# First attention: steps in every second unit, the feed-forward's last in the next pass, late first products of each half, and the key mix's shifted part on VectorE

### What is the reference?

```python
x = x + attn_a(layernorm(x))   # 16 heads of 8; low-rank keys and values; scores * exp(-0.0001*|i-j|); softmax
x = x + ffn(layernorm(x))
x = x + attn_b(layernorm(x))   # 16 query heads, one shared key/value head, rotary, causal
x = x + ffn(layernorm(x))

def ffn(x):                    # x_prev is x shifted by one token
    xr = mu_r * x + (1 - mu_r) * x_prev
    xk = mu_k * x + (1 - mu_k) * x_prev
    r = sigmoid(xr @ W_r.T)
    k = square(relu(xk @ W_k.T))
    return r * (k @ W_v.T)
```

### What does the change do?

Only passes of the first attention from job 1 on are touched. Their steps move to units 0, 2, 4, 6, 8, 10, 11, 12 and 14. The last product of the feed-forward (`ffn_v`, as `late_ffn_v`) moves from unit 15 to unit 0 of the next pass, for job 7 into the first pass of the second attention, and with it the gating on VectorE and the addition on GpSimd. Units 2 and 10, whose products are the first of a half, run no products; units 3 and 11 run two sets. The shifted part of the key mix, `part_k`, is computed by VectorE right behind the copy of `post_xt`, not by GpSimd, and VectorE's other work is reordered.

```diff
@@ -98,12 +98,10 @@
     if n == 0:
         return [(u, name, BOTH) for u, name in ((2, "pre_xt"), (3, "q"), (4, "k"), (7, "norms"), (9, "v"))]
     if kind_of(n) == "A":
-        steps = [(0, "pre_xt", BOTH)] if n == 1 else []
-        steps += whole(1, "q")
-        steps += [(4, "wo", BOTH)] + (whole(5, "v") + whole(7, "k") if nxt == "A" else whole(5, "kv"))
-        return steps + [(9, "norms", BOTH),
-                        (10, "post_xt", BOTH), *whole(12, "ffn_k"), (14, "ffn_r", BOTH), (15, "ffn_v", BOTH)]
-    steps = []
+        steps = whole(0, "pre_xt" if n == 1 else "late_ffn_v") + whole(2, "q") + whole(4, "wo")
+        steps += whole(6, "v") + whole(8, "k") if nxt == "A" else whole(6, "kv")
+        return steps + whole(10, "post_xt") + whole(11, "norms") + whole(12, "ffn_k") + whole(14, "ffn_r")
+    steps = whole(0, "late_ffn_v") if n == B else []
     if nxt:
         steps += [(1, "q", BOTH)]
     steps += [(3, "wo", BOTH)]
@@ -272,6 +270,8 @@
             return banks[name][h][:, 0:HALF]
 
         def copied(n, name):
+            if name == "ffn_v" and kind_of(n) == "A":
+                return AUX_AT[n + 1, "late_ffn_v"] + 1
             return AUX_AT[n, name] + 1
 
         def act_empties(n, name):
@@ -734,6 +734,8 @@
 
             for n in range(JOBS):
                 nxt = next_kind(n)
+                if 1 < n <= B:
+                    add_gated(n - 1)
                 if n and n + 2 < JOBS:
                     next_inputs(n)
                 if nxt == "A":
@@ -748,7 +750,6 @@
                     split(n, KP, "k")
                     split(n, KM, "k")
                     if n:
-                        scale_previous(pool, n, 0)
                         scale_previous(pool, n, 1)
                     square(n + 1)
                 elif nxt:
@@ -761,7 +762,7 @@
                     square(n + 1)
                 if n == 0:
                     next_inputs(n)
-                if n:
+                if n >= B:
                     add_gated(n)
             for h in range(2):
                 tiles = slice(2 * h, 2 * h + 2)
@@ -885,6 +886,8 @@
                         pe.wait_ge(mixed_r, n)
                     elif name == "ffn_v":
                         pe.wait_ge(k_acted, n)
+                    elif name == "late_ffn_v":
+                        pe.wait_ge(k_acted, n - 1)
                 if name == "pre_xt":
                     for t, c in tiles:
                         last = pe.transpose(aux[:, c], ln["pre"]["normed"][:, t, :], ident)
@@ -920,7 +923,7 @@
                 elif name == "ffn_r":
                     for t, c in tiles:
                         last = pe.matmul(aux[:, c], mix_r[:, c], w["w_r"], start=True, stop=True)
-                elif name == "ffn_v":
+                elif name in ("ffn_v", "late_ffn_v"):
                     for t, c in tiles:
                         last = pe.matmul(aux[:, c], act_k[:, c], w_v_half[:], start=True, stop=True)
                 if 1 in halves:
@@ -1053,11 +1056,15 @@
                     steps = [(name, halves) for at, name, halves in aux_steps(n) if at == u]
                     if kind_of(n) == "A":
 
+
+                        late, caught_up = u % 8 == 2, u % 8 == 3
                         scores_a(n, u, 0)
-                        if steps:
+                        if caught_up:
+                            behind(g - 1)
+                        elif steps and not late:
                             behind(g)
                         scores_a(n, u, 1)
-                        if not steps:
+                        if caught_up or not (steps or late):
                             behind(g)
                     else:
                         scores_b(n, u)
@@ -1316,63 +1323,64 @@
                     diagonal(n, u, 0)
                     if u == 0:
                         pre_sums(n, range(2))
-                    if u == 1:
-                        pre_sums(n, range(2, TILES))
-                        ln_variance("pre", n + 3)
-                    if u == 2:
-                        scale_o(n - 1, 1)
+                    if u == 1 and n > 1:
+                        gate_ffn(n - 1)
                     if u == 3:
+                        turn_o(n - 1)
+                    if u == 4:
                         fold(QP, n, "q") if nxt == "A" else swap_q(n)
                     if u == 5:
                         post_sums(n, range(2))
                     if u == 6:
                         ln_variance("post", n)
                     if u == 9 and nxt == "A":
-                        fold(KM, n, "k")
+                        fold(KP, n, "k")
                     if u == 10:
+                        take_o(n, 0)
+                    if u == 11:
+                        mix(n, 0)
+                    if u == 12:
                         read_norms(n)
-                    if u == 11:
-                        scale_o(n, 0)
                     diagonal(n, u, 1)
-                    if u == 0 and n == 1:
-                        copy_turned(n, "pre")
-                    if u == 7:
-                        turn_pre(n)
+                    if u == 0:
+                        if n == 1:
+                            copy_turned(n, "pre")
+                        pre_sums(n, range(2, TILES))
+                        ln_variance("pre", n + 3)
                     if u == 1:
                         take_o(n - 1, 1)
                     if u == 2:
+                        scale_o(n - 1, 1)
+                    if u == 3:
                         fold(QM, n, "q") if nxt == "A" else rope_cos(n)
-                    if u == 3:
-                        turn_o(n - 1)
                     if u == 4:
                         add_attention(n)
                     if u == 5:
                         post_sums(n, range(2, TILES))
                     if u == 6:
+                        turn_pre(n)
+                    if u == 7:
                         place_v(n) if nxt == "A" else rope_key(n)
-                    if u == 8:
-                        fold(KP, n, "k") if nxt == "A" else place_v(n)
                     if u == 9:
-                        take_o(n, 0)
+                        fold(KM, n, "k") if nxt == "A" else place_v(n)
                     if u == 10:
                         copy_turned(n, "post")
+                        scale_previous(dve, n, 0)
                     if u == 11:
-                        if nxt == "B":
-                            scale_previous(dve, n, 0)
-                        mix(n, 0)
+                        scale_o(n, 0)
                     if u == 12:
                         if nxt == "B":
                             scale_previous(dve, n, 1)
                         mix(n, 1)
                     if u == 13:
                         relu(n)
-                    if u == 15:
-                        gate_ffn(n)
 
             def job_b(n):
                 nxt, pre, final = next_kind(n), n + 2 < JOBS, n == JOBS - 1
                 for u in range(UNITS["B"]):
                     diagonal(n, u, 0)
+                    if u == 1 and n == B:
+                        gate_ffn(n - 1)
                     if u == 0 and pre:
                         pre_sums(n)
                     if u == 2:
```

### What does the profiler show before the change?

How to read it: one execution, slowest core, us unless ns; L and a number is a source line. 1 busy time by engine, 2 the same in 40 slices (tenths; PEclk the granted TensorE clock), 3 DMA queues, 4 the chain that set the end, 5 groups by cost and what they waited for, 6 DMA issues and landing times.

```text
span 530.2 us, 11554 instructions
## 1 busy us (share of the span) xinstructions
PE 483.2 (91%) x4423; PEld 189.1 (36%) x4423; DVE 387.8 (73%) x1072; ACT 422.9 (80%) x488; POOL 315.5 (60%) x365
## 2 busy tenths in 40 slices
PE   9789999989999999899999988998898889889895
PEld 7522233323333233233322333333333333334344
DVE  3557787887768878877787686868686868676676
ACT  3389998989989889898898887878687867767852
POOL 5654565785666747856574476767675757363311
PEclk9899999999999999999999999999899999999999
DMA  6832032230231312403301111121212121210000
GB/s 254 251 115 74 30 125 46 81 108 14 101 100 52 123 26 85 117 1 120 80 34 39 21 62 32 61 52 62 51 61 52 61 52 61 53 42 22 11 21 23
DMA packets 62778, 36.81 MB, mean 69 GB/s; under 512 B 33120, under 2 KB 59904, under 8 KB 62592
## 3 DMA queue, kind: packets, MB, share of 16 engines
q1 hardware_dynamic: 61328, 34.98, 21.7%
q10 hardware_dynamic: 1392, 1.05, 0.6%
HBM read 9.40 MB, written 5.64 MB: 28 GB/s over the span
## 4 chain that ended last, share of the span: by engine, by line
PE 46%; DVE 15%; POOL 10%; ACT 10%; SPq 7%; DMA 7%; issue 4%; ACTq 1%; DVEq 0%; POOLq 0%
PE o_bank L1012 18%; ACT probs L806 9%; POOL post_normed L545 5%; PE scores L952 4%; PE scores L955 4%; DMA pre_xt<-turned_dram 4%; PE aux_bank L896 3%; PE aux_bank L917 3%; DVE scores L1127 3%; SPq L611 2%; SPq L617 2%; SPq L586 2%; DMA keys_dram<-key_parts 2%; PE aux_bank L925 2%; PE aux_bank L922 2%
## 5 line engine op out<-in xcount | busy, mean ns | idle before, releaser
L806 ACT ACTIVATE probs<-scores 128x1024 f32<-128x1024 f32 (+1 forms) x448 | 404.6, 967 | 83.5 <-DVE scores L1127 67.1
L1127 DVE TENSOR_TENSOR scores<-scores,pack_fold 128x256 f32<-128x256 f32 x256 | 106.2, 426 | 54.9 <-PE scores L955 52.8
L1012 PE MATMUL o_bank<-probs,v_heads 128*32 128x512 f32 x1024 | 136.4, 604 | 4.3 <-DVE o_blocks L1214 4.3
L1012 PE MATMUL o_bank<-probs,v_shared 128*32 128x512 f32 (+3 forms) x1024 | 89.5, 445 | 0.0
L955 PE MATMUL scores<-stack 32*128 32x256 f16 (+3 forms) x512 | 66.4, 298 | 3.2 <-DMA stack<-parts 2.7
L968 PE MATMUL scores<-stack 32*128 32x256 f16 (+3 forms) x512 | 44.9, 305 | 13.4 <-ACT probs L806 12.3
L1127 DVE TENSOR_TENSOR scores<-scores,pack_rest 128x256 f32<-128x256 f32 x128 | 50.5, 422 | 9.0 <-PE scores L968 8.1
L952 PEld LDWEIGHTS scores<-stack 32*128 32x128 f16 x384 | 16.4, 91 | 103.4 <-ACT probs L806 91.4
L689 POOL TENSOR_TENSOR residual<-gated,residual 128x512 f32<-128x512 f32 x15 | 19.3, 1287 | 55.7 <-DVE gated L1266 55.7
L952 PE MATMUL scores<-stack 32*128 32x256 f16 (+2 forms) x384 | 47.8, 278 | 3.1 <-ACT probs L806 2.8
L545 POOL TENSOR_SCALAR pre_normed<-residual,pre_moments,pre_rstd 128x128 f32<-128x128 f32 x60 | 48.1, 812 | 2.6 <-POOL pre_rstd L670 2.5
(11 more groups left out here) (163 smaller groups left out, 661.0 us busy)
## 6 DMA issues: line engine op xcount, KB each, us to landing
stack<-parts SPq DMA_DIRECT2D x154, 128.0 KB, 2.1
turned_dram<-blocks_turned SPq DMA_DIRECT2D x13, 256.0 KB, 2.2
pre_xt<-turned_dram SPq DMA_DIRECT2D x52, 64.0 KB, 2.6
pack_rest<-pack_rest_dram SPq DMA_DIRECT2D x1, 1821.0 KB, 10.1
out_dram<-residual SPq DMA_DIRECT2D x7, 256.0 KB, 2.3
stack<-keys_dram SPq DMA_DIRECT2D x32, 32.0 KB
stack<-parts ACTq DMA_DIRECT2D x6, 128.0 KB, 2.6
pack_fold<-pack_fold_dram SPq DMA_DIRECT2D x1, 576.0 KB, 6.0
```

Source lines behind the costliest of these rows:

```text
L806: act.activation(dst, src, ACT.Exp, scale=scale / (LIFT * LIFT)).then_inc(exp_done, 1)
L1012: last = pe.matmul(o_bank[32 * j:32 * j + 32, q0:S], v, probs[:, g % 4, j, col:col + S - q0], start=first, stop=final and kt == 3)
L1127: dve.tensor_tensor(blocks, blocks, table_ap(table, 2), op).then_inc(diag_done, 1)
```

### What were the times without the change?

| | |
|---|---|
| time, median of 3 runs | 532.88 us (530.51 to 532.96) |
| the profiled execution's own time | 531.96 us |
| its span in the trace | 530.2 us |
| TensorE matmul (PE) busy | 483.2 us (91%) |
| TensorE weight load (PEld) busy | 189.1 us (36%) |
| ScalarE (ACT) busy | 422.9 us (80%) |
| VectorE (DVE) busy | 387.8 us (73%) |
| GpSimd (POOL) busy | 315.5 us (60%) |

### What was expected?

It took TensorE to set the first attention's pace, busy 28.41 of 30 us, so only idle time could be won: 9.3 - 2.8 - 2.8 is 3.7 us; it took 3.4 off 532.9, giving 529.5 us, range 523 to 537.

### Faster or slower?

Change in run time: +1.1%.

| | before | after |
|---|---|---|
| median of 20 runs | 531.76 us (528.29 to 536.09) | 536.82 us (533.07 to 540.97) |
| the profiled execution's own time | 531.96 us | 540.97 us |
| its span | 530.2 us | 538.9 us |
| its mean granted clock | 0.988 | 0.979 |
| a pass of the first attention (mean of five, below) | 34.89 us | 34.80 us |

The ratio is 1.0108, with a 95% interval of 1.0086 to 1.0131: the kernel became 1.1% slower (the medians alone differ by 5.06 us, 0.95%). The profiled execution of after is among its slowest, so its span of 538.9 us overstates the difference. Of the 8.7 us between the two spans, 2.4 lie ahead of the first transpose of job 0 and 1.7 behind job 8, in both of which the change touches nothing; 1.9 lie in jobs 1 to 7 and 2.7 in job 8.

What follows compares the result with a forecast made beforehand.

Steps and rivals of the forecast that it cites:

- GpSimd would start each pass later, behind the late gating: First attention, GpSimd's start of each pass: claimed to come later because the gating is late; no size of its own given.
- 9.3 us of TensorE's waits: First attention, seven passes: waits for key mix (5.2 us) and transposed output bank (4.1 us) should go, 9.3 us at most.
- 0.4 us of new waiting per pass behind the crowded work on VectorE: Before ffn_k, TensorE waits until VectorE's work behind the copy frees aux: 0.4 us per pass, 2.8 us in seven.
- 0.4 us for exponentials: Units 2 and 10 issue score tiles ahead of ScalarE; the 1.5 us slot wait grows 0.4 us per pass, 2.8 more.
- The price of the shifted part on VectorE: Key mix in the first attention: VectorE should need roughly the 0.7 us of its copy for the shifted part.
- The strongest way to slower: Crowded VectorE delays diagonals and aux, ScalarE starves: 2 us lost per pass against 1.3 won, about 538 us; slower: 0.21.

### Why was the prediction wrong?

It said 3.4 us faster; the kernel became 5 us slower (536.82 against 531.76 us, ratio 1.0108), which lies inside the stated range but on the other side. Two steps failed, and they are separate.

**What made it slower.** The prediction said that GpSimd would start each pass later, behind the late gating, and gave that no price. That is the first step that failed, for one pass. In the passes of the first attention it indeed cost nothing: they take 34.80 us where they took 34.89. The price is paid once, in the first pass of the second attention. GpSimd works in a fixed order: the addition of the last product (1.28 us), the layer norm's root, the rotated query, the second layer norm. That order is the same in both kernels. But the addition needs VectorE's gating, which now comes in unit 1 of the new pass, so GpSimd stands idle for 7.11 us ahead of it instead of 4.88, and from there to the end of the second layer norm it has no pause over 0.2 us in which to catch up. The first root starts 1.06 us behind the output bank's transpose instead of 0.84 us ahead of it, `post_normed` starts 10.9 us behind it instead of 9.4, and TensorE waits 2.0 us for it instead of 0.6. TensorE was busy for only 2.30 of the 5 us before 320 us, and in the next 5 us its granted clock averaged 0.66: a stretch of it ran at the lower of the two levels, 1.2 GHz. Together that pass lost 2.7 us. Two runs show the cause from both sides. With job 7's last product alone put back, the pass was 26.3 us again, as before the change, and the kernel took 534.4 us (ratio 1.0057). With that product alone moved late in the old kernel, the pass took 29.9 us and the kernel 533.2 us against 531.1 (ratio 1.0044). In all four kernels profiled with that product late the pass took 28.95 to 30.30 us, with a stretch at the lower clock in it; in all four without, 26.12 to 26.63 us and none. So this one move, at the seam of the two attentions, is the main cause that could be shown, with two fifths to a half of the loss by these two pairs of kernels. A third pair, with the norms read earlier in both, shows only 0.6 us (537.7 against 537.1), with four runs on one side that scatter by 5 us.

**Why nothing was gained against it.** This is the second step. The prediction counted 9.3 us of TensorE's waits (for the key mix and for the transposed output bank) as removable; they went, all of them. It then added 0.4 us of new waiting per pass behind the crowded work on VectorE and 0.4 us for exponentials, 2.8 us each over seven passes. The wait for exponentials rose by 1.9 us (1.5 to 3.4). The wait behind VectorE's work was 7.4 us. The fault is more than its size. The step took a wait that TensorE shows for a quantity that can be added and taken away. It cannot: with the norms read earlier, this wait of 7.4 us vanished completely and a pass took 35.11 us instead of 34.80. What bounds the stretch is VectorE, which from unit 10 to unit 12 copies, scales, mixes, rescales the output and reads the norms with no pause, while the diagonals that ScalarE needs stand in the same line. From the copy of `post_xt` to `relu_k` it needed 6.06 us before and 7.41 us after, 1.35 us more per pass, where the waits that went were worth 1.3 us. With the norms read earlier it needed 7.98 us. With the output scaling then moved out of that stretch (from unit 12 to unit 14, where VectorE has idle time) it needed 6.80 us; a pass fell by 1.03 us to 34.08, and the time from 1.0102 to 0.9966 of the kernel before (537.1 to 528.8 us).

**The price of the shifted part on VectorE.** The prediction put it at roughly the 0.7 us of a copy; that was too low. The shifted part took 0.93 us, and the mix behind it 1.31 us (1.18 before), while GpSimd was working in the same microseconds; in the passes of the second attention, where GpSimd does less beside them and stands idle during this mix, the two take 0.60 and 0.75 us. The Trainium skill, page "SBUF — State Buffer", section "SBUF: two separate sides", states that VectorE and GpSimd share one pair of ports, and that a VectorE instruction with two inputs from SBUF, as this mix has, and a GpSimd instruction that reads SBUF take it in turns, each for its whole length. The trace agrees in kind: the mix took 1.31 us beside GpSimd's work and 0.75 us without, and GpSimd's own scaling of the other part, which starts during the mix, took 2.00 us where it took 1.56 before.

**The strongest way to slower**, VectorE's crowded stretch starving ScalarE, was put at 538 us, with 2 us lost per pass against 1.3 won. The time is near, the mechanism is not: ScalarE's waits for diagonals did rise (21.7 to 26.4 us from 64 to 298 us), but the steady passes of the first attention did not become longer.

**What stays open.** With job 7's last product put back, 0.57% (interval 0.14 to 1.0%) remain. Of that, 0.6 us are seen in the traces from the first to the last pass of the first attention (243.76 us against 243.14): job 1's pass alone lost 0.7 (35.42 against 34.69), the later ones gave a little back. In that pass TensorE waits 1.49 us for a score slot, where the kernel before has no such wait. The mean clock of those runs was 0.992 against 0.994; within the 20 runs of the changed kernel a clock lower by 0.01 went with 3.7 us more, so about 0.7 us may hang on that. Those 0.7 us are an estimate from these two numbers. The rest isn't explained, and whether the clock falls more often in the changed passes was not tried by itself.

### What carries over to other kernels?

A wait that a trace shows on the busiest engine is where that engine stands, not what bounds it: before counting it as a gain, look at whether the engine that it waits for has any idle time around it, and if it has none, count that engine's work in the stretch. When work is put off into the next pass of a loop, price the seam, the one pass in which the next stage has another shape and another order, on its own; here five steady passes showed a gain of 0.4 us and the seam lost 2.7. An engine that works in a fixed order passes one late input on to everything behind it, even work that does not need that input. Times of a repeating landmark (the same transpose in each pass) tell a loss in the loop from a loss beside it, to 0.1 us, where whole runs scatter by 7 us.

### What did the runs show of the hardware?

The granted clock of TensorE fell to its lower level for a few microseconds at single waits of TensorE of about 2 us: 2.04 us in three kernels with job 7's product late, and 2.13 us in the fourth. In two of the four the fall began before the wait ended; with the late product alone moved, the granted clock averaged 0.70 from 312 to 313 us and the wait ended at 313.54. Behind a wait of 1.49 us in job 1 it fell in one trace and not in four others in which TensorE has the same wait, so that wait alone does not settle it. The stretch in job 1 cost 1.5 us: the first half of that pass took 19.88 us with it and 18.34 us in the kernel with job 7's product back, which has the same code there and no fall. Such stretches are much of the scatter between runs of one kernel: the 20 runs of the changed kernel lie between a mean clock of 0.996 (533.07 us) and 0.974 (540.89 us). The Trainium skill, page "TensorE: Matmul & The Clock Gate", section "What's actually happening", states that the clock depends on how busy the engine has been recently; the falls behind these waits agree with it.

The small output rescaling of 128x256 elements took 0.42 us in unit 11, beside GpSimd's `part_r`, and 1.18 us when it was moved to unit 12, beside GpSimd's `squares`; that the neighbour is the reason is read from the times alone. Where a short instruction stands can be worth more than the instruction itself: moving this one by two units took 1.03 us off a pass.
